# In a single block, one quarter of the sum over states is accumulated by transposes instead of identity products, and GpSimd makes its D*x

## The chip, the cores and the metric

The kernel runs on one core of a Trainium2 chip. The metric is the device time of the whole kernel in microseconds; before the change it is 1816.83 us, the median of 3 runs (1815.81 to 1818.44).

## The reference

A block of a state-space layer (4 sequences of 1024 tokens, width 256, inner width 512, 16 states) is followed by a mixture of 8 experts. All is in float32. The part that the change touches is the scan, its sum over the states and the term D*x:

```python
def step(h, inp):
    a_t, b_t, xc_t, c_t = inp
    h = a_t * h + b_t * xc_t[..., None]
    y = jnp.einsum('bds,bs->bd', h, c_t) + D_skip * xc_t
    return (h, y)
_, ys = jax.lax.scan(step, h0, xs)
out = ys.transpose(1, 0, 2) @ out_proj_w
...
x = x + _layernorm(_L0_attn_ref(_layernorm(x, axis=-1), ...), axis=-1)
x = x + _layernorm(_L0_ffn_ref(_layernorm(x, axis=-1), ...), axis=-1)
```

## The kernel before

The 4096 tokens are taken in 8 chunks of 512. A chunk has 64 slots, one for each of 16 states times 4 groups of 128 inner channels; in a slot ScalarE makes the decay, GpSimd the input, and VectorE runs one scan over 128 channels x 512 tokens. TensorE transposes the states of a slot to tokens x channels, where C is a scalar for each partition. Quarter 0 of the tokens is weighted by ScalarE into `hs` and summed in the bank `bY` by a product with the identity; quarters 1 to 3 are weighted and summed by VectorE in `yT`. Behind the chunk ScalarE copies `bY` to `yT`, TensorE transposes `yT` back to channels x tokens, and VectorE adds D*x into `xc`, from which the output product is made. Projections of the next chunk and the work behind the chunk before are spread over the same slots in a fixed order, so every engine's program is one interleaved list. Behind the scans 71 tiles of tokens go through the experts.

Of the kernel before, what the change touches and what calls it, by code (L numbers as in the profile page):

```python
# [9 lines left out]
ALU = mybir.AluOpType  # L10
# [3 lines left out]
P = 128  # L14
DM = 256
DI = 512
NS = 16
# [8 lines left out]
J = CH // P  # L26
KD = DM // P
ND = DI // P
# [26 lines left out]
          "sd": (SLOTS + 5, SLOTS + 7), "sum": 3}  # L55
DVE_AT = {"stats_x": 48, "inner": (16, 18, 20, 22), "y": (5, 7, 8, 9), "stats_out": (16, 22), "stats_xf": 35, "logit": 52, "max": 53, "index": 54,
          "place": 59, "base": 60, "position": 62, "sgs": (60, 61, SLOTS + 1)}
POOL_AT = {"var_x": 50, "norm_x": 54, "halo": 5, "dt": (43, 47, 51, 56), "var_out": 24, "norm_out": 28, "add": (33, 33, 33, 33), "var_xf": 37, "norm_xf": 41,
           "diff": 55, "token": 50, "chosen": 57, "picked": 61, "gates": SLOTS, "scatter": SLOTS + 2}

LATE = {("sd0", NCH - 2): SLOTS + 24, ("sd1", NCH - 2): SLOTS + 26, ("sd", NCH - 2): (SLOTS + 26, SLOTS + 28),
# [82 lines left out]
def program(nc, sem, sb, top, x_rows, out_rows, norm_w, in_proj_w, conv_w, dt_w, dt_b, A_log, B_w, C_w, D_skip,  # L144
# [4 lines left out]
    ident = sb("ident", [P, P])  # L149
# [28 lines left out]
    dt = [dt0, take(ND, CH)]  # L178
# [6 lines left out]
    xc = [xc0, take(ND, CH)]  # L185
    yT = [yT0, take(J, DI)]
# [26 lines left out]
    dskip = sb("dskip", [P, ND])  # L213
# [16 lines left out]
    hs = sb("hs", [P, 2, CH])  # L230
# [39 lines left out]
    bY = bank("bY")  # L270
# [10 lines left out]
    s_l1 = sem("s_l1"); s_l2 = sem("s_l2"); s_l3 = sem("s_l3"); s_xf = sem("s_xf"); s_x1s = sem("s_x1s")  # L281
    s_hd = sem("s_hd"); s_ex = sem("s_ex"); s_ln0 = sem("s_ln0"); s_ln1 = sem("s_ln1"); s_ln2 = sem("s_ln2")
    s_cx = sem("s_cx"); s_nx = sem("s_nx"); s_co = sem("s_co"); s_no = sem("s_no"); s_cl = sem("s_cl"); s_nl = sem("s_nl")
    s_cr = sem("s_cr"); s_ch = sem("s_ch"); s_cp = sem("s_cp"); s_te = sem("s_te"); s_on = sem("s_on"); s_rt = sem("s_rt"); s_hs = sem("s_hs"); s_ya = sem("s_ya"); s_y0 = sem("s_y0")
    s_m = sem("s_m"); s_e2 = sem("s_e2"); s_pos = sem("s_pos"); s_sc = sem("s_sc"); s_shs = sem("s_shs")
    s_pad = sem("s_pad"); s_padd = sem("s_padd"); s_z = sem("s_z"); s_tab = sem("s_tab"); s_tk = sem("s_tk")


    def at(name, c):
        return A[PLACE[name, c][0]]  # L290
# [29 lines left out]
    def all_emptied(e, names, c):  # L320
        for b in range(NQ):
            n = max([PLACE[name, c][1] for name in names if PLACE[name, c][0] == b], default=0)
            if n:
                e.wait_ge(free[b], n)
# [7 lines left out]
    GATES, INNERS, CONVS = ([f"{name}{d}" for d in range(ND)] for name in ("gate", "inner", "cv"))  # L332
# [166 lines left out]
    def pe_post(e, k, c):  # L499
        par = c % 2  # L500
        for d in range(ND):
            b = f"y{d}"
            if k == slot(POST, b, c):
                e.wait_ge(s_y, (J - 1) * NS * (c + 1))
                e.wait_ge(s_y0, c + 1)
                room(e, b, c)
                for j in range(J):
                    i = e.transpose(at(b, c)[:, j * P:(j + 1) * P], yT[par][:, j, d * P:(d + 1) * P], ident[:])
                i.then_inc(fullsem(b, c), 1)
        for h in range(2):  # L510
            b = f"out{h}"
            for q in range(2 * ND):
                if k == slot(POST, b, c) + q // 2:
                    if q == 0:
                        room(e, b, c)
                        if h == 0:
                            all_emptied(e, ["y0", "y1", "y2", "y3"], c)
                    j, kk = 2 * h + q // ND, q % ND
                    i = e.matmul(at(b, c)[:, (j % 2) * DM:(j % 2 + 1) * DM], xc[par][:, kk, j * P:(j + 1) * P], w_out[:, kk, :],  # L519
                                 start=(kk == 0), stop=(kk == ND - 1))  # L520
                    if q == 2 * ND - 1:
                        i.then_inc(fullsem(b, c), 1)
        for h in range(KD):
            b = f"xfT{h}"
            if k == slot(POST, b, c):
                e.wait_ge(s_xf, J * (c + 1))
                room(e, b, c)
                for j in range(J):
                    i = e.transpose(at(b, c)[:, j * P:(j + 1) * P], xf[:, j, h * P:(h + 1) * P], ident[:])
                i.then_inc(fullsem(b, c), 1)  # L530
        if k == slot(POST, "logit", c):
            room(e, "logit", c)
            all_emptied(e, ["xfT0", "xfT1"], c)
            for j in range(J):
                for h in range(KD):
                    i = e.matmul(at("logit", c)[:, j * E:(j + 1) * E], xfT[:, h, j * P:(j + 1) * P], w_gt[:, h, :], start=(h == 0), stop=(h == KD - 1))
            i.then_inc(fullsem("logit", c), 1)
        if k == slot(POST, "rank", c):
            e.wait_ge(s_m, c + 1)
            room(e, "rank", c)  # L540
            m = mm_[:].rearrange("p j e -> p (j e)")
            e.matmul(at("rank", c)[:, 0:(J + 1) * E], below[:], m, start=True, stop=False)
            for q in range(1, J + 1):
                i = e.matmul(at("rank", c)[:, q * E:(J + 1) * E], ones[:], m[:, 0:(J + 1 - q) * E], start=False, stop=(q == J))
            i.then_inc(fullsem("rank", c), 1)
        for t, (i0, n) in enumerate(SIT):
            b = f"sg{t}"
            q = k - slot(POST, b, c)
            if 0 <= q < KD:
                if q == 0:  # L550
                    room(e, b, c)
                i = e.matmul(at(b, c)[0:n, :], w_sg[:, q, i0:i0 + n], xfT[:, q, :], start=(q == 0), stop=(q == KD - 1))  # L552
                if q == KD - 1:
                    i.then_inc(fullsem(b, c), 1)
        for t, (i0, n) in enumerate(SIT):
            b = f"su{t}"
            q = k - slot(POST, b, c)
            if 0 <= q < KD:
                if q == 0:
                    room(e, b, c)  # L560
                i = e.matmul(at(b, c)[0:n, :], w_su[:, q, i0:i0 + n], xfT[:, q, :], start=(q == 0), stop=(q == KD - 1))
                if q == KD - 1:
                    i.then_inc(fullsem(b, c), 1)
        for h in range(2):
            b = f"sd{h}"
            for q in range(2):
                if k == slot(POST, b, c) + q:
                    if q == 0:
                        room(e, b, c)
                        if h == 0:  # L570
                            all_emptied(e, ["su0", "su1", "su2"], c)
                    j = 2 * h + q
                    for t, (i0, n) in enumerate(SIT):
                        i = e.matmul(at(b, c)[:, q * DM:(q + 1) * DM], sgs[0:n, t, j * P:(j + 1) * P], w_sd[0:n, t, :],  # L574
                                     start=(t == 0), stop=(t == NSI - 1))
                    if q == 1:
                        i.then_inc(fullsem(b, c), 1)
# [14 lines left out]
    def pe_add(e, c, k):  # L592
        n, d = divmod(k, ND)
        q = c * NS + n - 1
        if d != 2 or q < 0:
            return
        e.wait_ge(s_hs, q + 1)
        if q % NS == 0 and q:
            e.wait_ge(s_y0, q // NS)
        e.matmul(bY[:], ident[:], hs[:, q % 2, :], start=(q % NS == 0), stop=(q % NS == NS - 1)).then_inc(s_ya, 1)  # L600

# [144 lines left out]
    def act_summed(e, c, k):  # L748
        if k == ACT_AT["sum"] and c:
            e.wait_ge(s_ya, NS * c)  # L750
            e.copy(yT[(c - 1) % 2][:, 0, :], bY[:]).then_inc(s_y0, 1)

# [22 lines left out]
    def dve_post(e, k, c):  # L777
        par = c % 2
        for d in range(ND):
            if k == DVE_AT["y"][d]:  # L780
                filled(e, f"y{d}", c)
                e.scalar_tensor_tensor(out=xc[par][:, d, :], in0=xc[par][:, d, :], scalar=dskip[:, d:d + 1], in1=at(f"y{d}", c)[:],
                                       op0=ALU.mult, op1=ALU.add).then_inc(freesem(f"y{d}", c), 1)
        for h in range(2):
            if k == DVE_AT["stats_out"][h]:
# [133 lines left out]
    def pool_proj(e, k, c):  # L919
        par = c % 2  # L920
        if k == POOL_AT["halo"]:
            if c:
                all_filled(e, CONVS, c - 1)
            if c % 2:
                e.tensor_copy(xin[:, :, 0:TAPS - 1], xin[:, :, CH:CH + TAPS - 1]).then_inc(s_hd, 1)
            else:
                e.memset(xin[:, :, 0:TAPS - 1], 0.0).then_inc(s_hd, 1)
        for m in range(ND):
            if k == POOL_AT["dt"][m]:
                e.wait_ge(s_ln, ND * c + m + 1)  # L930
                e.tensor_tensor(dt[par][:, m, :], dt[par][:, m, :], u[par][:, m, :], ALU.add).then_inc(s_dt, 1)
            if k == POOL_AT["dt"][m] + 1:
                e.wait_ge(s_dt, ND * c + m + 1)
                emptied(e, f"cv{m}", c)
                e.tensor_tensor(u[par][:, m, :], dt[par][:, m, :], xc[par][:, m, :], ALU.mult).then_inc(s_u, 1)

    def pool_post(e, k, c):
        if k == POOL_AT["var_out"]:
# [533 lines left out]
```

## Time and profile before

| | before |
|---|---|
| time, median of 3 | 1816.83 us |
| profiled execution's own time | 1820.9 us |
| its span | 1819.1 us |
| TensorE busy, of the span | 1600.4 us (88%) |
| VectorE busy | 1157.1 us (64%) |
| GpSimd busy | 1039.3 us (57%) |
| ScalarE busy | 854.4 us (47%) |
| mean granted clock of TensorE | 0.955 |

The page shows one profiled execution. In its names PE is TensorE, PEld its weight loads, DVE VectorE, ACT ScalarE and POOL GpSimd; a number after L is the line of the kernel before. `arena` and `arena_t` are the large buffers that hold, among others, the states, `xc` and `yT`; `A` are the three shared banks. A busy share over the whole span mixes the scan stage with the expert stage, so a stretch of one chunk is read instead: ScalarE's copy of `bY` starts at 605.3 us for one chunk and at 741.3 us for the next, 136 us apart.

### The profile page before, as it was taken

What the parts mean: (1) busy time and instruction counts of PE and PEld (TensorE: products, weight loads), DVE (VectorE), ACT (ScalarE), POOL (GpSimd) and SP (SyncE); (2) the same over time, 40 slices, a digit from 0 to 9 for tenths busy, and PEclk for the clock granted to TensorE, in tenths of its full rate; (3) what the DMA queues carried; (4) which work ended last, traced back from release to release, by engine and by line L of the source; (5) the groups of instructions that cost most, each with busy time, mean ns of one, the idle gap of its engine ahead of it and who ended that gap; (6) DMA issues with size and microseconds to landing.
All of it is one profiled execution on the core that took longest, in us unless ns stands there. A gap on an engine that the chain in (4) does not pass through costs nothing.

```text
span 1819.1 us, 23416 instructions
## 1 busy us (share of the span) xinstructions
PE 1600.4 (88%) x6828; PEld 1037.3 (57%) x6828; DVE 1157.1 (64%) x1928; ACT 854.4 (47%) x1480; POOL 1039.3 (57%) x1225
## 2 busy tenths in 40 slices
PE   5888798898998898998898768699999999999990
PEld 2344455655555555645555545467677777777770
DVE  2299898898898898998898997222222222222225
ACT  3566657657657657657657554222112121221214
POOL 0578769769778779778779885312222222222224
PEclk9899999999999999999999978799999999999995
DMA  3111112211211211211211752514212221212215
GB/s 96 48 35 48 47 41 74 77 41 48 77 46 45 74 47 46 77 43 51 69 46 47 217 155 70 175 42 109 47 33 33 34 33 33 33 33 35 33 29 191
DMA packets 84393, 116.19 MB, mean 64 GB/s; under 512 B 11121, under 2 KB 58577, under 8 KB 84273
## 3 DMA queue, kind: packets, MB, share of 16 engines
q1 hardware_dynamic: 63344, 82.94, 14.7%
q0 software_dynamic: 16704, 27.57, 7.7%
q10 hardware_dynamic: 4224, 4.19, 0.7%
q8 instruction: 62, 1.02, 0.2%
q14 instruction: 59, 0.48, 0.1%
HBM read 81.05 MB, written 33.10 MB: 63 GB/s over the span
## 4 chain that ended last, share of the span: by engine, by line
PE 37%; DVE 4%; POOL 4%; issue 4%; ACT 2%; DMA 1%; POOLq 0%; DVEq 0%; ACTq 0%; SPq 0%
PE A L1241 10%; PE bA L1200 9%; PE bH L1200 9%; POOL arena L1005 2%; DVE arena L853 2%; PE bY L1224 2%; PE bH L589 1%; DVE arena_t L870 1%; DMA sum_scratch<-arena_t 1%; PE A L1232 1%; PE A L1224 1%; PE A L470 1%; PE A L519 1%; PE A L552 1%; PE A L574 1%
## 5 line engine op out<-in xcount | busy, mean ns | idle before, releaser
L1005 POOL TENSOR_TENSOR arena<-arena 128x512 f32<-128x512 f32 x512 | 645.9, 1274 | 184.7 <-DVE arena L853 182.0
L727 ACT ACTIVATE bA<-arena,a_neg 128x512 f32<-128x512 f32 x512 | 353.4, 692 | 282.8 <-DVE arena L853 277.7
L589 PEld LDWEIGHTS bH<-ident,arena 128*128 128x128 f32 x2048 | 256.8, 147 | 298.9 <-issue 158.0
L589 PE MATMUL bH<-ident,arena 128*128 128x128 f32 x2048 | 327.4, 286 | 69.1 <-DVE arena L853 57.0
L853 DVE TENSOR_TENSOR_SCAN arena<-bA,arena 128x512 f32<-128x512 f32 x256 | 306.9, 1214 | 44.7 <-ACT bA L727 32.4
L853 DVE TENSOR_TENSOR_SCAN arena<-bA,hl,arena 128x512 f32<-128x512 f32 x256 | 323.3, 1276 | 16.0 <-ACT bA L727 16.0
L1336 POOL DMA_INDIRECT sum_scratch<-arena_t x71 | 113.5, 1598 | 188.5 <-issue 160.3
L1372 ACT ACTIVATE arena_t<-bA 128x352 f32<-128x352 f32 x142 | 58.1, 461 | 324.0 <-PE bA L1200 324.0
L1241 PE MATMUL A<-arena,hT 128*128 x852 | 197.5, 382 | 0.8 <-ACT hT L1378 0.8
L1330 POOL DMA_DIRECT2D arena_t<-expert_in_scratch x71 | 40.6, 572 | 257.9 <-PE A L1232 201.7
L1200 PE MATMUL bA<-arena,arena_t 128*128 x568 | 179.8, 459 | 1.3 <-ACT arena_t L1383 1.3
L1200 PE MATMUL bH<-arena,arena_t 128*128 x568 | 179.8, 459 | 0.0
L1241 PEld LDWEIGHTS A<-arena,hT 128*128 128x128 f32 x852 | 157.4, 191 | 20.1 <-issue 1.0
L1409 DVE TENSOR_TENSOR arena_t<-arena_t,bH 128x352 f32<-128x352 f32 x142 | 67.6, 518 | 143.7 <-issue 134.5
L870 DVE SCALAR_TENSOR_TENSOR arena<-bH,bc,arena 128x512 f32<-128x512 f32 x180 | 132.3, 735 | 28.3 <-PE bH L589 28.2
L870 DVE SCALAR_TENSOR_TENSOR arena_t<-bH,bc,arena_t 128x512 f32<-128x512 f32 x180 | 132.4, 736 | 27.9 <-PE bH L589 27.3
L600 PE MATMUL bY<-hs,ident 128*128 128x512 f32 x256 | 138.3, 624 | 0.0
L1200 PEld LDWEIGHTS bA<-arena,arena_t 128*128 128x128 f32 x568 | 107.9, 190 | 50.5 <-issue 1.7
L1200 PEld LDWEIGHTS bH<-arena,arena_t 128*128 128x128 f32 x568 | 102.5, 190 | 45.3
L470 PE MATMUL A<-arena 128*128 128x512 f32 x256 | 124.5, 595 | 0.0
L1401 DVE COPY hT<-A 128x128 f32<-128x128 f32 (+1 forms) x142 | 34.1, 282 | 138.1 <-PE A L1224 138.1
L1416 DVE TENSOR_SCALAR arena_t<-A,gt 128x256 f32<-128x256 f32 x71 | 34.4, 484 | 133.4 <-PE A L1241 133.4
(190 smaller groups left out, 2084.8 us busy)
## 6 DMA issues: line engine op xcount, KB each, us to landing
arena<-b_scratch SPq DMA_DIRECT2D x128, 256.0 KB, 3.2
arena_t<-expert_in_scratch POOLq DMA_DIRECT2D x71, 132.0 KB, 2.4
arena<-in_L_ffn_Wg_dram SPq DMA_DIRECT2D x8, 704.0 KB, 6.2
arena<-in_L_ffn_Wu_dram SPq DMA_DIRECT2D x8, 704.0 KB, 7.8
arena<-in_L_ffn_Wd_dram SPq DMA_DIRECT2D x8, 640.0 KB, 8.4
arena<-in_L_attn_x_dram SPq DMA_DIRECT2D x8, 512.0 KB, 5.0
arena_x<-in_L_attn_x_dram SPq DMA_DIRECT2D x8, 512.0 KB, 5.0
x_scratch<-arena_x SPq DMA_DIRECT2D x8, 512.0 KB, 3.4
```

What stands on the lines that cost most here:

```text
L470: i = e.matmul(at(b, c)[:], w_tap[:, d, q, :], xin[:, d, q:q + CH], start=(q == 0), stop=(q == TAPS - 1))
L589: i = e.transpose(bH[g % NH][:, q * P:(q + 1) * P], hh[:, (n - 1) % 2, q, d * P:(d + 1) * P], ident[:])
L600: e.matmul(bY[:], ident[:], hs[:, q % 2, :], start=(q % NS == 0), stop=(q % NS == NS - 1)).then_inc(s_ya, 1)
L727: e.activation(bA[g % NA][:], dt[c % 2][:, d, :], ACT.Exp, scale=a_neg[:, d, n:n + 1]).then_inc(s_a, 1)
L853: e.tensor_tensor_scan(hh[:, n % 2, d, :], bA[g % NA][:], bb[:, k % NB, :], hl[:, n, d:d + 1] if c % 2 else 0.0, ALU.mult, ALU.add).then_i ...
L870: e.scalar_tensor_tensor(out=yy[:, d, :], in0=bH[g % NH][:], scalar=cm, in1=yy[:, d, :], op0=ALU.mult, op1=ALU.add).then_inc(s_y, 1)
L1005: e.tensor_tensor(bb[:, k % NB, :], u[c % 2][:, d, :], br[:, n % NR, :], ALU.mult).then_inc(s_bb, 1)
L1200: i = e.matmul(banks[f][:, 0:FH], xtT[:, t % 2, k, :], arena[:, bass.ds(ex * EW + (o + k * FI + f * FH), FH)], start=(k == 0), stop=(k == ...
L1241: i = e.matmul(bD[:, 0:DM], hT[:, t % 2, q, :], arena[:, bass.ds(ex * EW + (2 * KD * FI + q * DM), DM)], start=(q == 0), stop=(q == NF - 1))
L1336: e.indirect_dma_start(out=sh_d, out_offset=bass.IndirectOffsetOnAxis(ap=xt[:].bitcast(U32)[:, (t - 1) % NX, TOK:TOK + 1], axis=0), in_=yt ...
L1372: i = e.activation(sgm[:, t % 2, f * FH:(f + 1) * FH], bG[f][:, 0:FH], ACT.Silu)
L1409: i = e.tensor_tensor(hm[:, t % 2, f * FH:(f + 1) * FH], sgm[:, t % 2, f * FH:(f + 1) * FH], bU[f][:, 0:FH], ALU.mult)
```

## The change

The weighted quarter 0 in `hs` is now added to `bY` by four accumulating transposes, so the sum stands in channels x tokens. A first identity product puts D*x of that quarter, made by GpSimd in slot 37 of the projection, into `bY`. ScalarE copies `bY` straight into the first 128 columns of `xc`; the transposes of `yT` and VectorE's operation that adds D*x handle quarters 1 to 3 only. The wait for ScalarE's copy moves from the transposes to the first output product.

```diff
@@ pe_post: transposes of yT, and the output product
             if k == slot(POST, b, c):
                 e.wait_ge(s_y, (J - 1) * NS * (c + 1))
-                e.wait_ge(s_y0, c + 1)
                 room(e, b, c)
-                for j in range(J):
+                for j in range(1, J):
                     i = e.transpose(at(b, c)[:, j * P:(j + 1) * P], yT[par][:, j, d * P:(d + 1) * P], ident[:])
                 i.then_inc(fullsem(b, c), 1)
...
                         if h == 0:
+                            e.wait_ge(s_y0, c + 1)
                             all_emptied(e, ["y0", "y1", "y2", "y3"], c)
@@ pe_add
         if q % NS == 0 and q:
             e.wait_ge(s_y0, q // NS)
-        e.matmul(bY[:], ident[:], hs[:, q % 2, :], start=(q % NS == 0), stop=(q % NS == NS - 1)).then_inc(s_ya, 1)
+        if q % NS == 0:
+            e.wait_ge(s_ds, c + 1)
+            e.matmul(bY[:], ident[:], xds, start=True, stop=False)
+        for h in range(ND):
+            i = e.matmul(bY[:, h * P:(h + 1) * P], hs[:, q % 2, h * P:(h + 1) * P], ident[:], start=False, stop=(q % NS == NS - 1 and h == ND - 1),
+                         is_transpose=True)
+        i.then_inc(s_ya, 1)
@@ act_summed
-            e.copy(yT[(c - 1) % 2][:, 0, :], bY[:]).then_inc(s_y0, 1)
+            e.copy(xc[(c - 1) % 2][:, :, 0:P], bY[:].rearrange("p (d t) -> p d t", d=ND)).then_inc(s_y0, 1)
@@ dve_post
-                e.scalar_tensor_tensor(out=xc[par][:, d, :], in0=xc[par][:, d, :], scalar=dskip[:, d:d + 1], in1=at(f"y{d}", c)[:],
+                e.scalar_tensor_tensor(out=xc[par][:, d, P:], in0=xc[par][:, d, P:], scalar=dskip[:, d:d + 1], in1=at(f"y{d}", c)[:, P:],
                                        op0=ALU.mult, op1=ALU.add).then_inc(freesem(f"y{d}", c), 1)
@@ pool_proj; "skip" is 37, and xds is yT[0][:, 0, :]
+        if k == POOL_AT["skip"]:
+            all_emptied(e, CONVS, c)
+            if c:
+                e.wait_ge(s_ya, NS * (c - 1) + 1)
+            e.tensor_tensor(xds.rearrange("p (d t) -> p d t", d=ND), xc[par][:, :, 0:P], dskip[:].unsqueeze(2).broadcast_to([P, ND, P]), ALU.mult).then_inc(s_ds, 1)
```

## Rows read from the trace of the kernel before

**Rows 1.** Windows of one chunk; columns: start:end, length, PE, PEld, DVE, ACT, POOL, clock, DMA.
```profile
724.30:732.80 8.50, 8.50 (x37) 5.09 (x36) 5.81 (x9) 7.65 (x12) 4.12 (x6) 0.78 0.31 93
...
sum 136.00, PE 123.67 PEld 74.61 DVE 117.94 ACT 88.47 POOL 109.22; mean PE 7.73 PEld 4.66 DVE 7.37 ACT 5.53 POOL 6.83
```

**Rows 2.** Timeline of TensorE; columns: start us, us, what, times.
```profile
692.98 1.02 PE L600 MATMUL bY<-hs,ident 128*128 128x512 f32 x2
693.84 1.02 PE L489 MATMUL A<-arena_t,arena 128*128 128x512 f32 x2
694.70 0.60 PE L589 MATMUL bH<-ident,arena 128*128 128x128 f32 x4
695.14 1.02 PE L489 MATMUL A<-arena_t,arena 128*128 128x512 f32 x2
```

**Rows 3.** Groups by form, 600 to 1144 us; busy us, mean ns, then idle.
```profile
L1005 POOL TENSOR_TENSOR arena<-arena 128x512 f32<-128x512 f32 x253 | 319.1, 1273 | 86.3 <-DVE arena L853 84.9
...
L782 DVE SCALAR_TENSOR_TENSOR arena_t<-arena_t,dskip,A 128x512 f32<-128x512 f32 x12 | 8.6, 739 | 0.7 <-PE A L508 0.7
```

More of the change, by code:

```diff
@@ L57 @@
           "place": 59, "base": 60, "position": 62, "sgs": (60, 61, SLOTS + 1)}
-POOL_AT = {"var_x": 50, "norm_x": 54, "halo": 5, "dt": (43, 47, 51, 56), "var_out": 24, "norm_out": 28, "add": (33, 33, 33, 33), "var_xf": 37, "norm_xf": 41,
+POOL_AT = {"var_x": 50, "norm_x": 54, "halo": 5, "skip": 37, "dt": (43, 47, 51, 56), "var_out": 24, "norm_out": 28, "add": (33, 33, 33, 33), "var_xf": 37, "norm_xf": 41,
            "diff": 55, "token": 50, "chosen": 57, "picked": 61, "gates": SLOTS, "scatter": SLOTS + 2}
@@ L283, in program @@
     s_cx = sem("s_cx"); s_nx = sem("s_nx"); s_co = sem("s_co"); s_no = sem("s_no"); s_cl = sem("s_cl"); s_nl = sem("s_nl")
-    s_cr = sem("s_cr"); s_ch = sem("s_ch"); s_cp = sem("s_cp"); s_te = sem("s_te"); s_on = sem("s_on"); s_rt = sem("s_rt"); s_hs = sem("s_hs"); s_ya = sem("s_ya"); s_y0 = sem("s_y0")
+    s_cr = sem("s_cr"); s_ch = sem("s_ch"); s_cp = sem("s_cp"); s_te = sem("s_te"); s_on = sem("s_on"); s_rt = sem("s_rt"); s_hs = sem("s_hs"); s_ya = sem("s_ya"); s_y0 = sem("s_y0"); s_ds = sem("s_ds")
     s_m = sem("s_m"); s_e2 = sem("s_e2"); s_pos = sem("s_pos"); s_sc = sem("s_sc"); s_shs = sem("s_shs")
     s_pad = sem("s_pad"); s_padd = sem("s_padd"); s_z = sem("s_z"); s_tab = sem("s_tab"); s_tk = sem("s_tk")
+    xds = yT[0][:, 0, :]
     def at(name, c):
```

## The prediction

> The change acts in the scan stage, eight chunks of 512 tokens at 136 us each. TensorE and VectorE share the limit there: of one chunk's 136.00 us TensorE is busy 123.67 and VectorE 117.94, GpSimd 109.22 and ScalarE 88.47. TensorE fills some slices alone, such as the one from 724.30, where VectorE is busy only 5.81 of 8.50 us [rows 1].
>
> The main removal is on TensorE. An identity product over 512 columns runs as two instructions and holds the engine 0.86 us (from 692.98 to 693.84); four transposes of 128 columns hold it 0.44 us (from 694.70 to 695.14) [rows 2]. The new additions have the form of those transposes, so each should save 0.42 us: 16 times 0.42 is 6.7 us a chunk. The transposes of the first quarter before the y stage (4 a chunk, 0.11 us each) go too, 0.4 us; the new identity product that brings D*x into the sum costs 0.86 us. TensorE's net is 6.3 us a chunk, 50 us in eight.
>
> VectorE's four y operations of 739 ns handle 384 instead of 512 columns, about 0.7 us less a chunk at most. GpSimd gets one operation of about 1.27 us a chunk, going by its other products [rows 3]; it has 27 us of slack a chunk [rows 1], so I count little for it.
>
> Only part of the 50 us is on the path. Where VectorE's scans, ScalarE's decays and GpSimd's inputs pace the loop, TensorE merely idles longer. TensorE is full in about half of a chunk's slices, and in some of them VectorE is full as well. I take 35 to 40% of TensorE's net, about 2.3 us a chunk, plus 0.4 us of VectorE's: 2.7 us, eight times, is 22 us. The expert stage behind the scans is untouched.
>
> The strongest way to a slower kernel: accumulating transposes are not priced like plain ones but run as two passes with four weight loads, 1.72 us each, which adds 0.86 us to all 128 additions and, with half of it on the path, ends near 1870 us.
>
> I predict 1795 us, range 1777 to 1810; faster by over 0.2% with chance 0.87, within 0.2% 0.07, slower 0.06.

## The result and the profile after

The changed kernel took 1810.34 us, the median of 6 runs (1808.33 to 1814.42), beside 1818.64 us for the kernel before on the same chip (1815.81 to 1820.68). The ratio is 0.9958, with a 95% interval from 0.9943 to 0.9972: 8.3 us faster, or 0.4%. The forecast was 1795 us with a range from 1777 to 1810.

The page of the changed kernel gives, for TensorE, its busy time and its granted clock in 40 slices:

```profile
span 1812.6 us, 23920 instructions
...
PE 1569.5 (87%) x7068; PEld 1057.0 (58%) x7068; DVE 1152.0 (64%) x1928; ACT 854.1 (47%) x1480; POOL 1046.7 (58%) x1233
...
PEclk9899899999999999999999968799999999999995
```

TensorE's busy time fell by 30.9 us (from 1600.4), not by 50, and its mean granted clock fell from 0.955 to 0.945. The traced execution is the slowest of the six, 1814.42 us; the other five have a mean clock of 0.948 to 0.951. So what the trace of the changed kernel shows of the clock is the upper end.

The prices came out as forecast. The timeline of TensorE after, around one addition (L607; L592 are the transposes of the states):

```profile
695.34 0.60 PE L592 MATMUL bH<-ident,arena 128*128 128x128 f32 x4
695.78 0.60 PE L607 MATMUL bY<-ident,hs 128*128 128x128 f32 x4
696.22 1.02 PE L492 MATMUL A<-arena_t,arena 128*128 128x512 f32 x2
```

The addition holds the engine from 695.78 to 696.22, 0.44 us where the identity product held it 0.86 [rows 2]. The operations of the other engines, by form, from 600 to 1144 us of the changed kernel:

```profile
L1019 POOL TENSOR_TENSOR arena<-arena 128x512 f32<-128x512 f32 x250 | 315.1, 1273 | 82.9 <-DVE arena L862 81.5
...
L791 DVE SCALAR_TENSOR_TENSOR arena_t<-arena_t,dskip,A 128x384 f32<-128x384 f32 x12 | 7.0, 602 | 0.6 <-PE A L510 0.6
```

and GpSimd's new operation, by its line (ns, minimum, median and maximum):

```profile
L949 POOL TENSOR_TENSOR arena<-arena,dskip x4: 1032/1038/1040, 53.3 to 811.3; 128x512 f32<-128x512 f32 x4
```

VectorE's y operation went from 739 to 602 ns [rows 3], GpSimd's D*x costs 1.04 us and its other products are as long as before. The windows of the chunk that answers to the one shown of before [rows 1] have this slice and this sum:

```profile
720.10:728.60 8.50, 6.36 (x34) 3.68 (x32) 7.09 (x13) 7.17 (x13) 4.03 (x6) 0.98 0.29 93
...
sum 136.00, PE 118.76 PEld 74.72 DVE 117.23 ACT 88.38 POOL 111.49; mean PE 7.42 PEld 4.67 DVE 7.33 ACT 5.52 POOL 6.97
```

TensorE is busy 4.9 us less in the same 136.00 us, and the chunk is no shorter: the two copies of `bY` that bound it start at 601.1 and 737.2 us. The whole scan stage, from the first scan's start to the last's, before and after (columns: start:end, length, PE, PEld, DVE, ACT, POOL, clock, DMA):

```profile
80.70:1121.60 1040.90, 916.33 (x3974) 546.91 (x3972) 935.12 (x1246) 668.75 (x1069) 825.91 (x934) 0.96 0.21 64
```

```profile
80.30:1117.50 1037.20, 887.62 (x4216) 567.64 (x4214) 930.66 (x1246) 668.42 (x1069) 832.22 (x941) 0.94 0.20 64
```

Only 3.7 of the 6.5 us between the two spans (1819.1 and 1812.6) lie here; 2.4 us lie behind the last scan and 0.4 ahead of the first. Added up from the clock's record in the trace, the scan stage holds 91 us at half clock before and 128 us after. By the mean clocks of all executions (median 0.954 of 15 before, 0.9495 of 6 after) the usual difference is smaller: 0.0045 of the clock, where half clock takes away 0.5, is an estimate of 16 us more at half clock in a span of 1815 us.

One place where it fell is the start of a chunk. TensorE after, at the turn from the fifth chunk to the sixth, whose first scan starts at 730.1 us:

```profile
726.52 1.10 PE L564 MATMUL A<-arena_x 128*96 128x512 f32 x2
729.62 0.66 PE L592 MATMUL bH<-ident,arena 128*128 128x128 f32 x4 [2.00 <-DVE arena L862]
730.12 1.29 PE L564 MATMUL A<-arena_x 128*96 128x512 f32 x2
731.20 1.92 PE L453 MATMUL A<-arena 128*128 128x512 f32 x2
732.90 1.06 PE L592 MATMUL bH<-ident,arena 128*128 128x128 f32 x4
733.75 1.22 PE L453 MATMUL A<-arena 128*128 128x512 f32 x2
```

Behind 2.00 us of idle time the product that starts at 731.20 holds the engine 1.70 us, and four transposes 0.85 us: twice 0.86 and 0.44. These are the engine's two levels, 2.4 and 1.2 GHz. The page "TensorE: Matmul & The Clock Gate" of the Trainium skill (Part 1) describes these two levels, the lower one behind idle time; the rows here agree.

The length of this one idle time does not decide it. In the changed kernel 1.97 to 2.17 us of it stand at each of the last seven chunk starts, and the clock falls at five of them; at two it stays full behind 2.12 us. In the kernel before there are 1.73 to 2.25 us at six of the seven starts and 0.24 at one, and it falls at two. What else decides it was not followed up.

The waits of TensorE in the last half of the scan stage (600 to 1144 us: us in total, times, longest), before and after:

```profile
PE bH L589 <- DVE arena L853: 30.4, 22, 3.0
PE A L542 <- POOL mm_ L966: 6.4, 3, 3.0
```

```profile
PE bH L592 <- DVE arena L862: 38.8, 29, 3.0
PE A L545 <- POOL mm_ L980: 8.7, 3, 3.8
```

TensorE waits longer, for VectorE's scans above all. That left two theories. A: the other engines pace the loop and saved time of TensorE is idle time. B: the longer idle time also brought the clock down, and that took part of the gain back on the path.

### The profile page after: what moved, and what is told of

Read it like the earlier page. It is cut to its first block, busy times and chain, and to the rows that moved or that the text cites. A ratio compares the mean times of both kernels' runs of the same rounds, so it can differ in the third digit from the quotient of the medians.

```text
span 1812.6 us, 23920 instructions
## 1 busy us (share of the span) xinstructions
PE 1569.5 (87%) x7068; PEld 1057.0 (58%) x7068; DVE 1152.0 (64%) x1928; ACT 854.1 (47%) x1480; POOL 1046.7 (58%) x1233
## 4 chain that ended last, share of the span: by engine, by line
PE 37%; DVE 5%; issue 4%; POOL 3%; ACT 2%; DMA 1%; DVEq 0%; POOLq 0%; ACTq 0%; SPq 0%
PE A L1255 10%; PE bA L1214 9%; PE bH L1214 9%; DVE arena L862 2%; PE bY L1238 2%; POOL arena L1019 1%; PE bH L592 1%; DVE arena_t L879 1%; DMA sum_scratch<-arena_t 1%; PE A L1246 1%; PE A L522 1%; PE A L1238 1%; PE A L577 1%; PE A L564 1%; PE A L555 1%
## 5 line engine op out<-in xcount | busy, mean ns | idle before, releaser
L592 PEld LDWEIGHTS bH<-ident,arena 128*128 128x128 f32 x2048 | 260.8, 149 | 316.9 <-issue 147.6
L592 PE MATMUL bH<-ident,arena 128*128 128x128 f32 x2048 | 336.0, 292 | 89.0 <-DVE arena L862 75.5
L755 ACT ACTIVATE hs<-bH,bc 128x512 f32<-128x512 f32 x128 | 87.7, 685 | 47.9 <-PE bH L592 45.8
```

Source lines behind the costliest of these rows:

```text
L592: i = e.transpose(bH[g % NH][:, q * P:(q + 1) * P], hh[:, (n - 1) % 2, q, d * P:(d + 1) * P], ident[:])
L755: e.activation(hs[:, q % 2, :], bH[(c * SLOTS + k) % NH][:], ACT.Identity, scale=bc[cs % 2][:, 0, NS + q % NS:NS + q % NS + 1]).then_inc(s ...
```

## The experiments

The kernel before ran beside all four, at 1817.49 us (15 runs).

**The changed kernel with its idle time filled.** Transposes of a zero tile add zero to the open sum.

```diff
+    def fill(e, n):
+        for _ in range(n):
+            e.matmul(bY[:, 0:P], zro[:, 0:P], ident[:], start=False, stop=False, is_transpose=True)
@@ rank product (not in the last chunk)
+                fill(e, 16)
             e.wait_ge(s_m, c + 1)
@@ first transposes of a chunk
+            if k == 0:
+                fill(e, 14)
             e.wait_ge(s_scan, g)
@@ likewise fill(e, 10), fill(e, 6), fill(e, 14) ahead of room() of inner0, out0 and bT
```

> The changed kernel, with transposes of a zero tile (they add zero to the sum) put on TensorE just ahead of the waits where it stands idle: 16 ahead of the rank product, 14 ahead of slot 0 of a chunk, 10 ahead of the first inner projection, 6 ahead of the output product, 14 ahead of the B and C projection, 0.11 us each. Theory A (other engines pace the loop; TensorE's saved time is idle time): the fills sit in idle time and nothing is gained, 1810 us, within 2 us. Theory B (the longer idle time brought TensorE to its half clock, 128 us of the scan stage after against 91 before, and that took back part of the gain on the path): the half-clock time falls by 40 us or more and the kernel ends at 1800 to 1805 us.

It took 1801.12 us (4 runs), ratio 0.9904 (0.9888 to 0.9921): TensorE does more, and the kernel is 9.2 us faster than unfilled (9.8 by the two ratios). Half-clock time fell from 128 to 73 us. Its windows: slots 0 to 3 of the sixth chunk, slots 32 to 35 of it, and the scan stage:

```profile
725.80:733.10 7.30, 7.30 (x34) 4.57 (x33) 7.30 (x10) 4.57 (x8) 6.74 (x9) 1.00 0.26 72
...
790.20:800.00 9.80, 9.42 (x46) 4.71 (x45) 8.26 (x12) 5.87 (x11) 8.53 (x9) 1.00 0.31 76
...
80.10:1107.10 1027.00, 906.46 (x4623) 597.57 (x4622) 929.86 (x1247) 669.04 (x1069) 833.31 (x941) 0.96 0.21 65
```

The same two groups of slots in the changed kernel without fills:

```profile
730.10:738.90 8.80, 8.80 (x34) 5.39 (x33) 7.37 (x9) 4.58 (x8) 7.65 (x10) 0.81 0.18 63
...
797.20:808.70 11.50, 9.62 (x32) 4.03 (x31) 8.36 (x13) 5.92 (x11) 8.55 (x9) 0.85 0.26 68
```

With a clock of 1.00 in place of 0.81 and 0.85 they take 7.30 and 9.80 us instead of 8.80 and 11.50. These are among the largest differences; the table below has the means. The timeline of the filled kernel at the same turn of chunks (the view begins at 724 us and shows 8 of the 14 dummies) and at the rank product:

```profile
723.80 1.04 PE L435 MATMUL bY<-ident,zro 128*128 128x128 f32 x8
725.31 0.66 PE L606 MATMUL bH<-ident,arena 128*128 128x128 f32 x4 [0.47 <-DVE arena L876]
725.80 1.02 PE L576 MATMUL A<-arena_x 128*96 128x512 f32 x2
726.66 1.02 PE L457 MATMUL A<-arena 128*128 128x512 f32 x2
727.52 0.60 PE L606 MATMUL bH<-ident,arena 128*128 128x128 f32 x4
...
840.92 1.91 PE L435 MATMUL bY<-ident,zro 128*128 128x128 f32 x16
844.07 0.41 PE L557 MATMUL A<-mm_,below 128*128 128x40 f32 x2 [1.24 <-POOL mm_ L994]
```

The idle time ahead of the chunk's first transposes is 0.47 us where it was 2.00, and the products behind it (725.80, 726.66) are at 0.86 us. The gain also stands where the clock differs. Of the 96 groups of four slots in the second to the seventh chunk, 79 have the same half-clock time in both traces, within 0.3 us; together they are 0.5 us longer with the fills. The other 17 are 11.0 us shorter. A alone is refuted: B's mechanism is shown.

**The kernel before with the same fills**, the control (same diff).

> The kernel before, with the same fills at the same places. It is the control for the filled changed kernel. Theory A: 1818 us or a little more, since TensorE has less idle time here to hide the fills in. Theory B: it gains as well, but less than the changed kernel does, since it spends less time at the half clock: 1812 to 1816 us, so the distance between the two kernels grows from 8 us to 12 us or more when both are filled.

It took 1812.52 us (8 runs), ratio 0.9979 (0.9968 to 0.9989), 5.0 us faster than unfilled by the medians and 3.8 by the ratio; half-clock time fell from 91 to 57 us.

```profile
80.80:1117.90 1037.10, 945.16 (x4381) 583.91 (x4380) 935.05 (x1247) 668.68 (x1069) 826.11 (x934) 0.97 0.21 64
```

So the change is worth 11.4 us between the filled kernels (1812.52 to 1801.12) and 8.3 between the unfilled ones, or 13.6 and 7.6 by the ratios. B expected 12 or more between the filled ones. With intervals of 2 to 4 us on each of the two gains, their difference, 3 us by the medians and 6 by the ratios, is a rough size.

**TensorE's work given back.** Behind each addition but the last of a chunk, four transposes of the zero tile.

```diff
         i.then_inc(s_ya, 1)
+        if q % NS < NS - 1:
+            for h in range(ND):
+                e.matmul(bY[:, h * P:(h + 1) * P], zro[:, 0:P], ident[:], start=False, stop=False, is_transpose=True)
```

> The changed kernel, with four transposes of a zero tile behind each addition but the last of a chunk, 0.44 us each, so TensorE has the work of the kernel before again (53 us more) and everything else stays changed. If TensorE's time was on the path for 35 to 40% as I had forecast, this ends near 1830 us. Theory A: within 3 us of the changed kernel, 1810 to 1813 us. Theory B: between 1812 and 1818 us, since the clock's give-back is undone together with the gain.

It took 1813.57 us (8 runs), ratio 0.9971 (0.9960 to 0.9982). The group of the padding, by line, and the windows of slots 0 to 3 and 32 to 35 of the sixth chunk and of the scan stage:

```profile
L612 PE MATMUL bY<-ident,zro 128*128 128x128 f32 x480 | 74.5, 279 | 0.0
```

```profile
736.40:743.70 7.30, 7.30 (x34) 4.58 (x33) 7.30 (x10) 4.58 (x8) 6.74 (x9) 1.00 0.22 72
...
801.20:811.70 10.50, 8.62 (x39) 3.92 (x37) 8.41 (x12) 5.92 (x11) 8.58 (x9) 1.00 0.28 77
...
82.20:1120.90 1038.70, 917.08 (x4696) 610.66 (x4694) 931.38 (x1247) 668.80 (x1069) 833.59 (x941) 0.96 0.21 64
```

53 us more of TensorE's work cost 3.2 us, and the two intervals overlap (0.9960 to 0.9982 and 0.9943 to 0.9972). Half-clock time went back to 91 us, and slots 0 to 3 take 7.30 us with more work, where they took 8.80 with less. This size fits both theories; the 1830 us that a share of 35 to 40% asks for is refuted. The 3.2 us are the cost of the work less what the clock gave back, so they are no measure of the work's share alone.

**As much work added on VectorE.**

```diff
         g = c * SLOTS + k
+        if d == 2:
+            e.bn_stats(sx[:], zro[:, 0:DM])
         if g < ND or d == 0:
             return
```

> The changed kernel, with one statistics operation of VectorE over 256 columns of a zero tile, about 0.41 us, for each group of four slots: 128 of them, 53 us in all, the same amount as the padding of TensorE. Theory A, with VectorE full in about 9 of 16 groups of slots: 25 to 45 us slower than the changed kernel, 1835 to 1855 us. If TensorE paces the loop instead: under 12 us slower, below 1822 us.

It took 1829.2 us (4 runs), ratio 1.0054 (1.0037 to 1.0071). The added operations; one of them in VectorE's timeline, with what follows it; slots 24 to 27 of the sixth chunk and the scan stage:

```profile
L870 DVE BATCH_NORM_STATS2 sx<-zro 128x6 f32<-128x256 f32 x129 | 51.8, 402 | 0.0
```

```profile
798.37 0.41 DVE L870 BATCH_NORM_STATS2 sx<-zro 128x6 f32<-128x256 f32 x1
798.69 0.74 DVE L882 SCALAR_TENSOR_TENSOR arena_t<-bH,bc,arena_t 128x512 f32<-128x512 f32 x1
```

```profile
794.20:801.20 7.00, 6.44 (x31) 3.65 (x30) 7.00 (x11) 4.53 (x9) 4.98 (x6) 1.00 0.15 37
...
80.10:1133.60 1053.50, 889.20 (x4216) 566.49 (x4214) 970.26 (x1374) 668.32 (x1069) 833.36 (x941) 0.94 0.21 63
```

The added work is less than planned: one operation is listed with 402 ns, but the next starts 0.32 us behind it (798.37 to 798.69), and VectorE's busy time in the scan stage rose by 39.6 us (930.66 to 970.26). So about 41 us on VectorE cost 18.9 us, nearly half, where 53 us on TensorE cost 3.2. The time at half clock is 128 us in both kernels, so it doesn't explain the difference. The cost is below the 25 to 45 us that A expected and above the 12 us that would speak for TensorE. By the starts of the scans (means of the second to the seventh chunk), nine of the sixteen groups of slots became 0.27 to 0.34 us longer: there VectorE is full and its operation shows nearly whole, as in slots 24 to 27, 7.00 us for 6.70 without it. Three became 0.06 to 0.16 us longer, and four became shorter, 1.4 us together. So A had the number of full groups right, and its sum too high: the operation is cheaper, and part of the delay is made up elsewhere in the chunk. VectorE paces more of the loop than TensorE does.

**Where the time went, by slots.** The table is worked out from the starts of VectorE's scans in the five traces: the mean length of a group of slots over the second to the seventh chunk, in us.

| slots | before | changed | before, filled | changed, filled | changed, TensorE padded |
|---|---|---|---|---|---|
| 0-3 | 7.40 | 7.99 | 7.29 | 7.22 | 7.40 |
| 4-11 (y stage) | 17.95 | 17.32 | 17.88 | 17.33 | 17.39 |
| 12-19 | 18.38 | 19.03 | 18.22 | 18.29 | 18.52 |
| 28-35 | 17.52 | 16.56 | 17.23 | 16.30 | 17.55 |
| 52-55 | 8.31 | 8.06 | 8.30 | 8.06 | 8.32 |
| 56-59 | 11.95 | 12.20 | 11.86 | 12.13 | 11.99 |
| 20-27, 36-51, 60-63 | 52.90 | 52.99 | 53.03 | 53.08 | 52.95 |
| chunk | 134.41 | 134.16 | 133.81 | 132.42 | 134.11 |

The row of slots 20-27, 36-51 and 60-63 holds seven of the sixteen additions and did not move. The y stage gained 0.6 us, padded or not, so that part does not come from the cheaper additions. Slots 28 to 35 and 52 to 55 gained 1.2 us, and lost it again when TensorE was padded: this is the additions' gain on the path. Slots 0 to 3 and 12 to 19 lost 1.2 us, and the fills gave 1.5 back. Slots 56 to 59 lost another 0.25, but as much between the two filled kernels (11.86 and 12.13); why was not followed up.

Set side by side, the traces of the kernel before and of the changed one divide by the clock as well. Of the same 96 groups, 75 have the same half-clock time in both: together they became 9.3 us shorter. The 15 with more half-clock time became 8.4 us longer, and the 6 with less 0.7 us shorter. At the same clock the change is thus worth about 1.5 us a chunk. The filled pair gives the same, 8.8 us in 87 groups. The small difference between the two unfilled chunks (134.41 and 134.16) owes something to the slow traced execution; by the medians the clock took back less.

## Why the prediction was wrong

The main cause of the outcome: the cheaper additions, 16 a chunk at 0.44 us in place of 0.86, took about 50 us of work from TensorE, but in most of a chunk the other engines set the pace, so little of it lay on the path: where the clock was the same, a chunk became about 1.5 us shorter, not 2.7 as forecast, and 0.6 of that is the y stage. And the longer idle time let TensorE fall to half clock more often, 128 us of the scan stage against 91 in the traces, which took back about 3 us (by the medians) to 6 (by the ratios): the change is worth 11 to 14 us when dummy work fills TensorE's idle time in both kernels, and 8 without. With up to 60 dummy transposes a chunk (6.6 us) in TensorE's idle time the changed kernel took 1801.12 us, 9.2 us less than without, though TensorE did more.

- The price of an addition was right: 0.86 us as an identity product, 0.44 us as four transposes. So was the net for TensorE by work. Its busy time in the scan stage fell by only 28.7 us (916.33 to 887.62), because 34 us more of it ran at half clock (120.2 us against 86.4), where a busy engine does 17 us less work: 28.7 and 17 are 46.
- The step that failed was the share: "35 to 40% of TensorE's net, about 2.3 us a chunk". The forecast read TensorE as filling half of a chunk's slices. But a busy TensorE is not one that sets the end. In slots 24 to 27 both engines read as full (6.60 of 6.60 us before), and there 0.42 us less for TensorE changed nothing. Seven of sixteen groups of four slots did not move (52.90 and 52.99 us together). The additions gained 1.2 us of a chunk, 19% of 6.3, in slots 28 to 35 and 52 to 55. With four dummy transposes behind each addition, 53 us more of TensorE's work, the changed kernel took 1813.57 us, 3.2 us more, where that share would have cost some 20 (the same dummies brought the half-clock time back from 128 to 91 us, which hides a few us of their cost, not 17); about 41 us more on VectorE, a 0.32 us operation in each group, cost 18.9 us (1829.2 us).
- The slice of 8.50 us that the forecast named as full of TensorE alone, with VectorE busy 5.81 us, had a granted clock of 0.78 in its row. Its start, in the kernel before:

```profile
721.48 0.65 PE L542 MATMUL A<-mm_,below 128*128 128x40 f32 x2 [3.05 <-POOL mm_ L966]
723.64 2.05 PE L561 MATMUL A<-arena_x 128*128 128x512 f32 x2
725.48 1.06 PE L589 MATMUL bH<-ident,arena 128*128 128x128 f32 x4
```

Behind 3.05 us of idle time four transposes hold the engine 0.86 us. So 8.50 us at 0.78 are 6.6 us of work at full clock: it was full because it was slow. The three waits for that product (L542 before, L545 after) grew from 6.4 to 8.7 us with the change. The forecast saw the full engine and did not use the clock beside it.
- The clock was left out of the sum altogether. In the mean of six traced chunks, slots 0 to 3 and 12 to 19 became 1.2 us longer. At the start of the sixth chunk slots 0 to 3 took 8.80 us at a granted clock of 0.81 in the changed kernel, 7.30 us at 1.00 in the one whose idle time was filled with dummy transposes and in the one with four behind each addition, as in the kernel before. The change is worth 11.4 us when both kernels are filled (1812.52 to 1801.12) and 8.3 us when neither is.
- VectorE's part was right in size: its y operation went from 739 to 602 ns, 0.55 us a chunk, and the slots of the y stage became 0.6 us shorter, also in the kernel with dummy transposes behind each addition. That is about 5 us of eight chunks. How much of it is VectorE's shorter operation, the four transposes fewer or the wait that moved was not told apart.
- GpSimd's new operation took 1.04 us where 1.27 was assumed. Slots 36 to 39, where it stands, went from 6.81 to 6.83 us: it cost nothing there, as assumed.
- The strongest way to a slower kernel, that accumulating transposes cost 1.72 us for four, did not occur: four held the engine 0.44 us.

What stays open: the filled kernels still run 73 and 57 us of the scan stage at half clock, so what a clock without any fall would give was not measured; and 2.4 us of the difference of the two profiled spans lie behind the last scan, of which the shorter y stage of the last chunk accounts for some, the rest was not followed up.

## What to carry to other kernels

Before a saving on an engine is counted, go through a period of the loop group by group and ask whether a second engine is full in the same stretch; where both were here, a saving on one was worth nothing. Beside each stretch in which TensorE looks full read its granted clock: at half clock such a stretch is long for its clock and not for its work, and less work for TensorE elsewhere may make it longer. Where such idle time can't be removed, harmless transposes into an open sum, ahead of the wait and no longer than it, may be worth more than the work saved: here 9.2 us against 8.3.

## What the runs showed of the hardware

Adding about 6.6 us of dummy work a chunk to TensorE made both kernels faster, by 9.2 us (changed) and 5.0 us (before). The dummies were float32 transposes of zeros, and with them the half-clock time of the scan stage went from 128 to 73 us and from 91 to 57 us. The page "TensorE: Matmul & The Clock Gate" of the Trainium skill (Part 4) says that the full clock does not engage for transpose-mode work. Here it is otherwise: four transposes held the engine 0.44 us at full clock and 0.85 us at half clock, and behind the dummies and 0.47 us of idle time the next products ran at 0.86 us, full clock, where behind 2.00 us of idle time they took 1.70 us. Whether a TensorE with nothing but transposes would be held at full clock, no run here shows.

A transpose in float32 that adds to an open sum costs what a plain one costs: 0.44 us for four, in the changed kernel as additions from 695.78 to 696.22 us and as transposes of the states from 695.34 to 695.78.

More work on TensorE left it less time at half clock, but the sum of its idle time does not give that time. The scan stage held 125 us idle and 91 at half clock before, 150 and 128 with the change, and 122 and 91 with four dummies behind each addition. With dummies ahead of the waits it held 121 and 73 in the changed kernel and 92 and 57 in the kernel before. With an operation added on VectorE it held 164 idle and again 128 at half clock.

An operation of VectorE can hold the engine for less than it is listed with: statistics over 256 columns, listed with 0.41 us at 798.37, were followed by the next operation 0.32 us later.
